# Twelve expert tiles fixed after five of eight token blocks, and the bf16 head of w1 cast by DMA

### Which function is being tuned?

```python
x = x + gru(layernorm(x), W)                 # x: [16, 256, 128] float32, 4096 tokens; W: [384, 128]
# gru: gates = xn @ W.T -> forget, input, hidden; log-space gates, h_t = f*h_(t-1) + i*g(hidden) per sequence
tokens = layernorm(x).reshape(-1, 128)
expert = argmax(tokens @ gate_w.T)           # 8 experts, one per token
h = gelu(tokens @ w1[expert])                # w1: [8, 128, 512]
x = x + (h @ w2[expert]).reshape(x.shape)    # w2: [8, 512, 128]
```

### Which lines change?

The count of each expert's tokens is also taken after five blocks. Since full tiles of rows that have been scattered by then can't change any more, twelve slots are fixed from it (whole tiles only) and SyncE loads them once those five blocks' rows have landed. The first slots are normalised and transposed, and the first is multiplied, within the last two steps of the first phase. The other 27 slots are planned after the eighth block, without the tiles already taken, and wait for fillers and all rows as before. Routing of a block (residual, logits, one-hot, rank) moves one step later, logits and ranks get a PSUM bank of their own, and the two alternating sets of three gate banks share their middle bank, that of the hidden gate. The head of w1 is made by four casting DMA transfers from SBUF to SBUF on GpSimd's queue, issued in step -1; all four subtractions are in VectorE's step -1.

```diff
+    EARLY, EARLY_BLOCKS = 12, 5
...
+        gates = ctx.enter_context(nc.psum_tensor("gates", [P, 5, N], f32))
+        LG = ctx.enter_context(nc.psum_tensor("LG", [P, 512], f32))
+
+        GATES = [gates[:, 0:3, :], gates[:, 2:5, :]]
+        FORGET = [gates[:, 0, :], gates[:, 4, :]]
+        INPUT = [gates[:, 1, :], gates[:, 3, :]]
+        HIDDEN = gates[:, 2, :]
+        PAIR = [gates[:, 0:2, :], gates[:, 3:5, :]]
...
+            sp.wait_ge(s["early_ready"], 1)
+            next_rows = places(slot_at[0:1, 0:GROUP])
+            for q in range(2):
+                sp.wait_ge(rows_scattered[q], 16 * BT * ((EARLY_BLOCKS + 1 - q) // 2))
+            for g in range(EARLY // GROUP):
+                for m, at in enumerate(next_rows):
+                    sp.dma_start(xg[g * GROUP + m][:], rows[bass.ds(at, P), :]).then_inc(rows_loaded[g], 16)
+                if (g + 1) * GROUP < EARLY:
+                    next_rows = places(slot_at[0:1, (g + 1) * GROUP:(g + 2) * GROUP])
+
...
-            for g in range(NG):
+            for g in range(EARLY // GROUP, NG):
...
+            def rstd_of_slots(g):
+                c = slice(g * GROUP, (g + 1) * GROUP)
+                wait(pool, "aggr2", g + 1)
+                pool.tensor_tensor(ve2[:, c], mv2[:, c, 1], ln_eps[:, 0:GROUP], ALU.add).then_inc(s["ve2_done"], 1)
+                wait(pool, "ve2_done", g + 1)
+                pool.tensor_tensor(rstd2[:, c], ve2[:, c], neg_half[:, 0:GROUP], ALU.pow).then_inc(s["rstd2_done"], 1)
+
             for i in STEPS:
+                if i == NB - 1:
+                    rstd_of_slots(0)
+                if i == NB:
+                    rstd_of_slots(1)
                 if is_block(b := i - 1):
                     wait(pool, "place_done", b + 1)
                     scatter_rows(b, 0, BT)
+                if i == -1:
+                    pool.wait_ge(s["w1_loaded"], 16)
+                    for c in range(4):
+                        c4 = slice(c * E * F // 4, (c + 1) * E * F // 4)
+                        pool.dma_start(w1h[:, c4], w1[:, c4]).then_inc(w1h_parts[c], 16)
...
-                    dve.tensor_copy(w1h[:, c4], w1[:, c4]).then_inc(s["w1h_done"], 1)
-                    dve.wait_ge(s["w1h_done"], c + 1)
+                    dve.wait_ge(w1h_parts[c], 16)
                     dve.tensor_tensor(w1l[:, c4], w1[:, c4], w1h[:, c4], ALU.subtract).then_inc(s["w1l_done"], 1)
...
+            def tiles_of_counts(spare, tiles):
+                after(dve.tensor_copy(n_f[:], COUNT[0:1, :]))
+                dve.tensor_scalar(n_up[:], n_f[:], float(spare), None, ALU.add).then_inc(s["early_read"], 1)
+                after(dve.tensor_tensor(fill_f[:], n_f[:], region_at[0:1, :], ALU.add))
+                after(dve.tensor_scalar(nt_i[:], n_up[:], 7, None, ALU.arith_shift_right))
+                after(dve.tensor_copy(tiles[:], nt_i[:]))
+
+            def walk(first, n):
+                after(dve.tensor_tensor_scan(cs[:], scan_ones[0:1, :], nt[:], 0.0, ALU.mult, ALU.add))
+                after(dve.tensor_tensor(past[:, 0:n], slots_of(cs[:], n), slot_no[:, 0:n].unsqueeze(2).to_broadcast([1, n, E]), ALU.is_le))
+                dve.tensor_reduce(e_of[:, 0:n], past[:, 0:n], AX.X, ALU.add)
+                after(dve.tensor_tensor(past_hop[:, 0:n], past[:, 0:n], slots_of(hop[:], n), ALU.mult))
+                after(dve.tensor_reduce(hops[:, 0:n], past_hop[:, 0:n], AX.X, ALU.add))
+                dve.tensor_scalar(slot_w[:, first:first + n], e_of[:, 0:n], float(E - 1), float(F), ALU.min, ALU.mult)
+
+            def plan_early():
+                after(dve.tensor_scalar(hop[:], nt[:], -float(P), float(REGION), ALU.mult, ALU.add))
+                walk(0, EARLY)
+                after(dve.tensor_scalar(early_cs[:, 1:E + 1], cs[:], float(EARLY), None, ALU.min))
+                dve.tensor_tensor(slot_at[:, 0:EARLY], hops[:, 0:EARLY], slot_rows[:, 0:EARLY], ALU.add).then_inc(s["early_ready"], 1)
+                after(dve.tensor_tensor(taken[:, 0:E], early_cs[:, 1:E + 1], early_cs[:, 0:E], ALU.subtract))
+
+            def plan_late_a():
+                tiles_of_counts(P - 1, tiles_all)
+                dve.tensor_copy(fill_at[:], fill_f[:]).then_inc(s["fillers_ready"], 1)
+
+            def plan_late_b():
+                dve.tensor_scalar(first_row[:], taken[:, 0:1], float(P), None, ALU.mult)
+                dve.tensor_tensor(nt[:], tiles_all[:], taken[:, 0:E], ALU.subtract)
+                after(dve.tensor_tensor(hop[:], tiles_all[:], taken[:, 1:E + 1], ALU.subtract))
+                after(dve.tensor_scalar(hop[:], hop[:], -float(P), float(REGION), ALU.mult, ALU.add))
+                walk(EARLY, NS - EARLY)
+                after(dve.scalar_tensor_tensor(at_f[:, 0:NS - EARLY], hops[:, 0:NS - EARLY], first_row[:, 0:1], slot_rows[:, 0:NS - EARLY], ALU.add, ALU.add))
+                dve.tensor_scalar(slot_at[:, EARLY:NS], at_f[:, 0:NS - EARLY], fill_f[0:1, E - 1:E], None, ALU.min).then_inc(s["slots_ready"], 1)
+
+            def stats_of_slots(g):
+                dve.wait_ge(rows_loaded[g], 16 * GROUP)
+                for m in range(g * GROUP, (g + 1) * GROUP):
+                    ins = dve.bn_stats(st2[:, m], xg[m][:, 0:D])
+                ins.then_inc(s["stats2"], 1)
+
+            def aggregates_of_slots(g):
+                dve.wait_ge(s["stats2"], g + 1)
+                for m in range(g * GROUP, (g + 1) * GROUP):
+                    ins = dve.bn_aggr(mv2[:, m], st2[:, m])
+                ins.then_inc(s["aggr2"], 1)
+
+            def norm_of_slot(m):
+                wait(dve, "rstd2_done", m // GROUP + 1)
+                wait(dve, "xg_turned", m - 2)
+                dve.tensor_scalar(xn2[:, m % 3], xg[m][:, 0:D], mv2[:, m, 0:1], rstd2[:, m:m + 1], ALU.subtract, ALU.mult).then_inc(s["norm2"], 1)
+
+            def rest_of_slot(m):
+                wait(dve, "xh_done", m + 1)
+                wait(dve, "up_done", m - 2)
+                dve.tensor_tensor(xl[:, m % 3], PX[m % 2], xh[:, m % 3], ALU.subtract).then_inc(s["xl_done"], 1)
+
...
-                if i in (1, 2, 3, 4):
-                    dve.wait_ge(s["w1_loaded"], 16)
-                    split_w1((i - 1,))
...
+                if is_block(b := i - 1):
...
                     c = slice(b * BT, (b + 1) * BT)
                     wait(dve, "hb_ready", b + 1)
                     dve.tensor_tensor(row[:, c, 0:D], x[:, c, :], T1[:].rearrange("p (t d) -> p t d", t=BT), ALU.add).then_inc(s["x2_done"], 1)
...
+                if i == NB - 1:
+                    stats_of_slots(0)
+                    aggregates_of_slots(0)
+                if i == NB:
+                    norm_of_slot(2)
+                    rest_of_slot(1)
...
+                if i == -1:
+                    split_w1((0, 1))
...
+                if is_block(a := i - 1):
+                    wait(dve, "rank_ready", a + 1)
+                    if a == EARLY_BLOCKS - 1:
+                        dve.wait_ge(s["early_counts"], 1)
+                    if a == NB - 1:
+                        dve.wait_ge(s["n_ready"], 1)
+                    dve.tensor_tensor(sel[:], RANK.rearrange("p (t e) -> p t e", t=BT), O[:, a, 0:BT], ALU.mult).then_inc(s["ranks_used"], 1)
+                    wait(dve, "ranks_used", a + 1)
+                    wait(dve, rows_scattered[a % 2], 16 * BT * (a // 2))
+                    with nc.allow_low_precision("whole numbers below 2**24"):
+                        dve.tensor_reduce(place[:, a % 2], sel[:], AX.X, ALU.add).then_inc(s["place_done"], 1)
+                    if a == EARLY_BLOCKS - 1:
+                        tiles_of_counts(0, nt)
+                if i == NB - 1:
+                    norm_of_slot(0)
+                if is_block(b := i + 1):
+                    q = b % 2
+                    wait(dve, "ln_done", b + 1)
+                    dve.tensor_tensor(sg_pair[q], PAIR[q], sg_pair[q], ALU.min).then_inc(s["ls_done"], 1)
+                    wait(dve, "ls_done", b + 1)
+                    dve.tensor_tensor(nd[:, q], sg_forget[q], sg_input[q], ALU.subtract).then_inc(s["nd_done"], 1)
+                if i == -1:
+                    split_w1((2, 3))
+                if i == EARLY_BLOCKS:
+                    plan_early()
...
+            plan_late_a()
+            for n in range(0, NS + 4):
...
+                if is_slot(n + 3):
+                    norm_of_slot(n + 3)
+                if is_group(g := n // GROUP + 2) and n % GROUP == 0:
+                    stats_of_slots(g)
+                if is_slot(n + 2):
+                    rest_of_slot(n + 2)
+                if is_group(g) and n % GROUP == 0:
+                    aggregates_of_slots(g)
+                if n == 0:
+                    plan_late_b()
...
+            def load_channels(m):
+                if m in (0, EARLY):
+                    pe.wait_ge(s["early_ready" if m == 0 else "slots_ready"], 1)
+                _, found = nc.values_load_multi_w_load_instructions(
```

(229 more changed lines are left out.)

97 lines of the change are left out of this document (27 added, 70 removed).

### What did one profiled run look like?

How to read it: one execution, slowest core, us unless ns; L and a number is a source line. 1 busy time by engine, 2 the same in 40 slices (tenths; PEclk the granted TensorE clock), 3 DMA queues, 4 the chain that set the end, 5 groups by cost and what they waited for, 6 DMA issues and landing times. The chain is left out here.

```text
span 196.9 us, 3957 instructions
## 1 busy us (share of the span) xinstructions
PE 143.0 (73%) x1142; PEld 113.4 (58%) x1142; DVE 116.0 (59%) x429; ACT 92.5 (47%) x162; POOL 100.9 (51%) x130
## 2 busy tenths in 40 slices
PE   7986696796976795182700069999999999999900
PEld 2542272744644534082600059999999999999900
DVE  2904788959889998947380265665555655653200
ACT  2359999877485956803000024434444344334200
POOL 3532204807554747434351032777777777777530
PEclk9999799558589969655555557999999999999995
DMA  5999900101000001010123333445211111111000
GB/s 151 255 364 293 254 4 13 44 2 40 13 29 27 30 27 42 27 40 13 40 68 94 81 84 82 111 108 131 65 35 37 32 43 40 36 35 47 19 0 0
DMA packets 15779, 14.06 MB, mean 71 GB/s; under 512 B 2172, under 2 KB 12679, under 8 KB 15760
## 3 DMA queue, kind: packets, MB, share of 16 engines
q1 hardware_dynamic: 13488, 9.60, 17.8%
q0 software_dynamic: 2272, 4.22, 6.8%
HBM read 9.07 MB, written 5.20 MB: 72 GB/s over the span
## 5 line engine op out<-in xcount | busy, mean ns | idle before, releaser
L240 POOL DMA_INDIRECT rows_by_expert<-row,place x32 | 35.7, 1114 | 41.0 <-DVE place L364 33.7
L258 POOL DMA_INDIRECT out_dram<-yo,xg x39 | 38.4, 986 | 12.1 <-issue 9.6
L313 ACT ACTIVATE hid<-gates 128x512 f32<-128x512 f32 x39 | 23.3, 597 | 40.0 <-PE gates L584 40.0
L596 PE MATMUL gates<-w,hid 128*128 x312 | 41.7, 278 | 0.0
L596 PEld LDWEIGHTS gates<-w,hid 128*128 128x128 f32 x312 | 38.2, 194 | 0.0
L582 PE MATMUL gates<-xh,w1h 128*128 128x128 bf16 x156 | 31.6, 228 | 0.6 <-DVE xl L486 0.6
L583 PE MATMUL gates<-xl,w1h 128*128 128x128 bf16 x156 | 31.3, 226 | 0.0
L584 PE MATMUL gates<-xh,w1l 128*128 128x128 bf16 x156 | 31.3, 226 | 0.0
L486 DVE TENSOR_TENSOR xl<-T,xh 128x128 bf16<-128x128 f32 x39 | 11.4, 291 | 28.9 <-ACT xh L317 28.8
L548 PE MATMUL gates<-xnT,WT 128*128 128x512 f32 x32 | 22.2, 832 | 4.3 <-ACT xnT L300 4.3
L588 PE MATMUL T<-ident,xn 128*128 128x128 f32 x39 | 11.4, 297 | 15.3 <-DVE xn L473 15.3
(11 more groups left out here) (103 smaller groups left out, 265.6 us busy)
## 6 DMA issues: line engine op xcount, KB each, us to landing
xg<-rows_by_expert SPq DMA_DIRECT2D x39, 64.5 KB, 1.9
x<-in_L_attn_x_t_dram SPq DMA_DIRECT2D x8, 256.0 KB, 6.4
w<-in_L_ffn_w_dram SPq DMA_DIRECT2D x1, 2048.0 KB, 11.3
out_dram<-yo,xg POOLq DMA_INDIRECT x39, 2.3
rows_by_expert<-filler SPq DMA_DIRECT2D x8, 64.5 KB, 3.4
rows_by_expert<-row,place POOLq DMA_INDIRECT x32, 2.4
W_nat<-in_L_attn_W_dram SPq DMA_DIRECT2D x1, 192.0 KB, 3.4
gw_nat<-in_L_ffn_gate_w_dram SPq DMA_DIRECT2D x1, 4.0 KB
```

The costliest lines, as they stand in the source:

```text
L240: pool.indirect_dma_start(rows, bass.IndirectOffsetOnAxis(place[:, b % 2, t:t + 1], 0), row[:, b * BT + t, :], None, bounds_check=last_row ...
L258: pool.indirect_dma_start(out_rows, bass.IndirectOffsetOnAxis(xg[n - 4][:, D:D + 1].bitcast(i32), 0), yo[r][:], None, bounds_check=last_to ...
L313: act.activation(hid[:, n % 3], PU[n % 3], ACT.Gelu).then_inc(s["gelu_done"], 1)
L596: ins = pe.matmul(PY[m % 3], hid[:, m % 3, c * P:(c + 1) * P], w2[:, bass.ds(w + c * D, D)], start=(c == 0), stop=(c == FC - 1))
```

### How fast was the old version?

| what | value |
|---|---|
| median of 3 runs | 198.93 us |
| the profiled execution, its own time | 198.62 us |
| its span in the profile | 196.9 us |
| TensorE (PE) busy | 143.0 us (73%) |
| VectorE (DVE) busy | 116.0 us (59%) |
| GpSimd (POOL) busy | 100.9 us (51%) |
| ScalarE (ACT) busy | 92.5 us (47%) |
| mean granted TensorE clock | 0.824 |

### What happened to the run time?

The edit saved 4.1% of the run time.

The changed kernel takes 190.39 us (median of 4 runs, 189.73 to 192.22) against 199.01 us for the kernel before. The ratio is 0.9585, with a 95% interval of 0.9499 to 0.9671, so the change brings about 8.3 us. In some executions of the kernel before (one of the four here, at 202.24 us, and two of the seven beside the experiments) the chip was in a slower state; the ratios leave these out, and without them its median is 198.93 us here and 198.83 us there. The profiled execution took 192.22 us, with a span of 190.4 us; it was 1.8 us above the median, and the durations read from it may be above the usual by that much in all.

The account below looks back on a forecast made before the run. Once the hand-over wait is filled, TensorE sets the pace: phase one to about 99 us, 38 slots 71.8, allowance 5, tail 6.9 give 182.7, plus 2 between time and span 184.7; predicted 184.5 us, range 179 to 190.5.

Parts of the forecast that it names:

- The main cause of the gain: Hand-over between the phases: 16.8 us with TensorE nearly idle; twelve early slots hold about 23 us of its work.
- some gain possible: First phase: VectorE's costs and savings a draw, with possible gain as routing comes off the chain of a block; no size.
- the part on w1 a draw: First phase, VectorE: four casts of 0.68 us saved, against early subtractions of 1.23 us waiting for w1 and casting transfers.
- the first phase end at 99 us as before: End of the first phase: about 99 us, unchanged, with slot 0 done within it.
- strongest way to the other side: VectorE step -1: slow casting transfers hold it 10 us, later routing and slow late loads eat the rest; about 201 us; slower 0.07.
- the late slots: After the first phase: early slots' 23 us of work exceeds the 12.7 us to late slots' first statistics; should come in time.
- 71.8 + 5 + 6.9: After the first phase: 38 slots 71.8 us; lower clock, late planning and small waits 5 us; tail 6.9 us.
- The cost per slot: TensorE behind the hand-over: 790 products at 21 a slot are 37.6 slots, so 1.89 us a slot.
- The window of 71 us: Stretch behind the hand-over in the kernel before: TensorE busy 68.02 us of 71, so it sets the pace.
- the tail: Behind the last product, at the end of the kernel: 6.9 us.

### Why the gain came, and why it was smaller than forecast

The forecast was 184.5 us, with a range of 179 to 190.5 us. Measured were 190.39 us, at the upper edge; by the ratio 0.9585 on 198.93 us it would be 190.7 us, just past it. The gain was 8.3 us (4.2%) where 14.4 us (7.2%) had been forecast.

**The main cause of the gain was foreseen.** Before, 16.8 us passed between the last product of the blocks (98.92 us) and the first with w1 (115.72 us), as slots could be planned and loaded only after all blocks. With twelve slots fixed from five blocks, slot 1 starts 0.02 us after the last product of the blocks (105.67 after 105.65 us). With the early slots and the new order of routing, but the head of w1 still cast by VectorE, the kernel took 186.84 us against 198.83 us for the kernel before, and by the ratio of 0.9379 this part brings about 12.4 us. Early slots and routing were not tried apart, but the last scan stood at 91.44 us in that kernel and at 91.32 us in the kernel before: the gain lies behind the blocks, and the "some gain possible" from routing did not show there. Slot 1 started 16.4 us earlier (100.81 against 117.18 us), slot 4 only 11.4 us (111.58 against 123.00 us), so 5 us were lost again on slots 1 to 3.

**The step that failed is the one that called the part on w1 a draw.** The forecast set the four casts saved on VectorE against a wait of unknown length, and let the first phase end at 99 us as before. It ends at 105.65 us. In VectorE's program the first subtraction stands ahead of block 0's first gate operation. VectorE waited 14.83 us there: until 16.0 us for w1, then 9.1 us for the first casting transfer. The gate operation, whose input was ready at 17.9 us, began at 28.03 us instead of 17.27 us, the gate banks stayed taken, TensorE idled for 11.44 us, and its granted clock over 20 to 30 us fell from 0.83 to 0.51. That this is the cause is shown from two sides. With the subtractions alone moved to steps 1 to 4, and the transfers untouched, the kernel took 185.03 us. With the part on w1 alone put into the kernel before, that one took 205.97 us instead of 198.83 us (ratio 1.0362). Against the changed kernel with the head still cast by VectorE, the part on w1 costs 4.1 us by the ratios (0.9585 and 0.9379) where the forecast put nothing; that is most of the 6.2 us between 184.5 and 190.7 us. In the traces of these two, the last scan is 4.9 us later (96.30 against 91.44 us), and so is the last product of the first phase (105.65 against 100.78 us). The forecast had this very wait as its strongest way to the other side, with 10 us, and left it out of its sum; it came, at its full size, but the late slots, which were to go wrong with it, came in time.

**Why the loss is less than the delay.** The gate operation was 10.8 us late, but the last scan only 5.0 us. The four steps that held a cast and a subtraction (0.68 + 1.23 us) no longer do. In the new schedule VectorE's work there goes straight into the step: from one scan to the next the changed kernel takes 8.1 us (44.56 to 52.69), the kernel with the subtractions spread over the steps takes 9.3 us (35.55 to 44.83), and the one with a cast and a subtraction in each 10.0 us (35.66 to 45.65). So 5.8 us come back. In the kernel before, the same move gave back 4.8 us by the fifth scan (70.68 against 65.44 us, where the gate operation was 10.0 us late), but 2.1 us were lost again by the seventh (89.46 against 82.08 us). For the logits between the sixth and the seventh scan VectorE waits 2.53 us, until 85.39 us, at a granted clock of 0.62 from 80 to 85 us; in the kernel before it had waited 0.79 us for them, until 78.02 us, at 0.97 from 75 to 80 us. So the two parts don't simply add: 12.4 us won and 7.2 us lost (by the ratio) would leave 5.2 us, and 8.3 us were measured. That difference of 3.1 us is hardly clear of the intervals of the three ratios; the scans in the traces bear it out, with 7.4 us of delay left in one kernel and 4.9 to 5.0 us in the other.

**Why a transfer took so long.** Issued at 16.0 to 17.9 us, the four compete with w2 and the tokens of blocks 4 to 7, and land in 9.1 to 11.9 us; issued from 40.5 us on, when nothing else loads, they land in 3.0 to 5.8 us. The forecast had not asked what else the DMA engines had to do then, though they were full: a share of 1.10 from 10 to 20 us in the kernel before. The Trainium skill, "DMA: Bandwidth & Descriptors", section "Issuing engines are not separate DMA queues", says that transfers started by ScalarE, SyncE or GpSimd all run on the same 16 DMA engines and interleave. The two landing times agree with it.

**The rest of the sum held in total, though not each term.** From the last product of the blocks to the end of the span the forecast had 71.8 + 5 + 6.9 = 83.7 us; the trace has 190.4 - 105.65 = 84.8 us. That the total agrees is in part luck, since errors cancel. Slot 3 (the first is slot 0) and the last product of the kernel before:

```profile
121.32 0.22 PE L582 MATMUL gates<-xh,w1h 128*128 128x128 bf16 x1
...
184.12 2.90 PE L596 MATMUL gates<-w,hid 128*128 x24
```

Slot 4 and the last product of the changed kernel:

```profile
116.36 0.22 PE L611 MATMUL gates<-xh,w1h 128*128 128x128 bf16 x1
...
179.14 1.06 PE L699 MATMUL LG<-w,hid 128*128 x8
```

The cost per slot was too high. The changed kernel takes 1.77 us a slot from slot 4 (116.36 us) to slot 38 (176.63 us), and the kernel before 1.78 us from slot 3 (121.32 us) to slot 38 (183.45 us), not 1.89; most slots start 1.68 us apart, and some 1.85 to 2.06. The window of 71 us from which 1.89 was taken reached 3 us past the last product, which ends at 187.0 us; without them it would have given 1.81. For the same reason the tail was too short: it is 9.9 us in the kernel before and 10.2 us in the changed one (from 180.2 us), not 6.9. And slots 1 to 3 are slow, 10.7 us from 105.67 to 116.36 us, where three at 1.77 us would take 5.3: the transposes wait for VectorE, 1.91 us at the longest, as it also plans the late slots there, and the granted clock is still 0.51 from 105 to 116 us. How the two share the loss was not tried. The late slots indeed came in time.

On the clock, the Trainium skill, "TensorE: Matmul & The Clock Gate", section "What's actually happening", gives 1.2 GHz as the state after idling and 2.4 GHz as the busy one. The changed kernel's trace agrees early on: a granted clock of 1.00 (2.4 GHz) from 10 to 20 us, with TensorE 6.73 us busy, then 0.51 (nearly all at 1.2 GHz) from 20 to 30 us, with it 1.14 us busy. But a busy stretch did not always have the high level: from 50 to 55 us of the kernel before, TensorE is busy for 4.95 of 5 us at a granted clock of 0.50.

### What carries over to other kernels?

When work moves from a busy engine to a DMA, look at where the engine waits for the result, not only at what it saves: a wait that stands ahead of the critical operation in an engine's program holds that operation up. Here a wait of 14.83 us made the first gate operation 10.8 us late and the kernel some 4 us slower than with the casts left on VectorE, while the same subtractions two to five steps later waited for nothing and turned 190.4 into 185.0 us. Before putting a landing time into a sum, look at what the DMA engines already carry in that stretch; it was 3 to 6 us here without loads, and 9 to 12 us beside them. And when a window is used to price a loop, end it at the last product, or a part of the tail is counted in the price of the loop.

### What did the runs show of the hardware that was not expected?

Four casting transfers within SBUF, of 256 KB each as written, took 3.0 to 5.8 us to land in a stretch without loads, while GpSimd was busy for only about 0.57 us to issue one. With them the DMA share from 40 to 50 us was 0.68, where it was 0.11 in the kernel that differs only in their time of issue and in the steps of the subtractions; that is about 6 us of all 16 engines (0.57 x 10 us), more than twice the 2.6 us in which VectorE makes the same four casts. Such a transfer is cheap for the engine that it relieves, and not for the DMA engines.

The price of a stall depended on the schedule around it: nearly the same delay of the first gate operation (10.0 and 10.7 us) moved the last scan by 7.4 us when the part on w1 was put into the kernel before, and by 4.9 us when it was put into the kernel with early slots and later routing.
